# Normalising x on ScalarE one chunk ahead, with the bias tables left to GpSimd

**Trace summary.** One profiled execution on the slowest core, in us unless ns is written; L12 is line 12 of the kernel. 1 busy time (PEld: TensorE's weight loads), 2 busy tenths in 40 slices (PEclk: granted clock), 3 DMA queues, 4 the chain that ended last, 5 costly groups with the idle time before them and its releaser, 6 DMA issues. The chain is left out here.

```text
span 1552.5 us, 34013 instructions
## 1 busy us (share of the span) xinstructions
PE 1384.9 (89%) x12848; PEld 931.6 (60%) x12848; DVE 1093.6 (70%) x2581; ACT 881.5 (57%) x1252; POOL 473.5 (30%) x399
## 2 busy tenths in 40 slices
PE   1787359999999999899999999689999999999967
PEld 1666124444344344344444443489999999999967
DVE  3454889998899899899999980156666665665635
ACT  2233007776677677677777778345565555565532
POOL 7742215777654224400000000112222122122215
PEclk8788559999999999999999999899999999999989
DMA  3574452644436765523333100676565565565685
GB/s 110 176 203 176 95 168 74 94 98 104 92 80 172 195 195 135 156 54 49 48 49 42 14 9 12 249 226 153 149 162 152 150 162 151 150 163 149 152 215 188
DMA packets 201824, 200.68 MB, mean 129 GB/s; under 512 B 83823, under 2 KB 174625, under 8 KB 200515
## 3 DMA queue, kind: packets, MB, share of 16 engines
q1 hardware_dynamic: 175010, 131.53, 35.2%
q0 software_dynamic: 26656, 66.99, 14.8%
HBM read 133.89 MB, written 68.77 MB: 131 GB/s over the span
## 5 line engine op out<-in xcount | busy, mean ns | idle before, releaser
L938 ACT ACTIVATE probs<-sc 128x1024 f32<-128x1024 f32 x512 | 522.9, 1025 | 217.0 <-PE sc L854 159.7
L971 DVE CUSTOM_DVE_ANT_0 biased<-sm,bias_qk 128x512 bf16<-128x512 f32 x576 | 374.6, 689 | 44.9 <-PE sm L811 37.8
L1121 PE MATMUL gu<-w_all,x_hi 128*128 x1136 | 291.1, 329 | 1.8 <-DVE x_lo L1224 1.1
L811 PE MATMUL sm<-stack 62*128 62x512 f32 x1024 | 236.2, 457 | 39.2 <-DVE rowmax L974 18.8
L838 PE MATMUL sc<-stack 64*128 64x512 f32 x1024 | 259.1, 502 | 12.8 <-DMA stack<-maxT 12.8
L974 DVE TENSOR_REDUCE rowmax<-sm 128x1 f32<-128x512 f32 x384 | 247.5, 686 | 10.2 <-PE sm L811 4.1
L1097 POOL DMA_INDIRECT sum_dram<-ys,row_of x71 | 110.1, 1551 | 400.7 <-ACT ys L1197 400.7
L838 PEld LDWEIGHTS sc<-stack 64*128 64x128 f32 x1024 | 96.4, 185 | 221.7 <-issue 189.3
L1121 PEld LDWEIGHTS gu<-w_all,x_hi 128*128 128x128 f32 x1136 | 201.0, 189 | 2.8 <-issue 2.7
L1237 DVE TENSOR_TENSOR h_lo<-ht,h_hi 128x384 fp32r<-128x384 f32 x142 | 72.6, 553 | 158.7 <-ACT h_hi L1190 158.7
L1121 PE MATMUL gu<-w_all,x_lo 128*128 x568 | 183.5, 323 | 0.0
(11 more groups left out here) (171 smaller groups left out, 1934.3 us busy)
## 6 DMA issues: line engine op xcount, KB each, us to landing
wd_raw<-w_dn_in SPq DMA_DIRECT2D x142, 384.0 KB, 3.8
stack<-qk_dram SPq DMA_DIRECT2D x192, 128.0 KB
qk_dram<-w_gu SPq DMA_DIRECT2D x32, 512.0 KB, 3.2
w_raw<-w_gu_in POOLq DMA_DIRECT2D x8, 1408.0 KB, 6.5
w_split<-w_all POOLq DMA_DIRECT2D x4, 2816.0 KB, 12.8
w_all<-w_split POOLq DMA_DIRECT2D x4, 2816.0 KB, 24.4
xs_dram<-w_gu POOLq DMA_DIRECT2D x18, 512.0 KB, 3.1
xs<-xs_dram SPq DMA_DIRECT2D x71, 128.0 KB, 3.1
```

Of the source, the lines that this page charges most:

```text
L811: nc.tensor.matmul(sm[:, slot, :], stacks[buf][rows, 0, hp, P * j:P * j + P], stacks[buf][rows, 1, hp, HALF * half:HALF * half + HALF], st ...
L938: nc.scalar.activation(probs[:, step % 2, 2 * hp:2 * hp + 2, :], sc[:, 2 * hp:2 * hp + 2, :], ACT.Exp, scale=1.0 / SCALE_INV).then_inc(sem ...
L971: nc.vector.tensor_tensor_reduce(biased[:, slot], sm[:, slot, :], table, 1.0, LOWEST, ALU.add, ALU.max, to).then_inc(sem["ring_free"], 1)
L1121: last = nc.tensor.matmul(gu[:, 2 * j + which, 0:IC], x[:, k, :], w_all[:, bass.ds(e * (2 * GK) + at, IC)], start=(i == 0), stop=(i == 3 * ...
```

**Old kernel.**

| what | value |
|---|---|
| time, median of 3 runs | 1554.04 us (1549.27 to 1554.92) |
| the profiled execution: time / span | 1554.42 / 1552.5 us |
| busy over the span: PE / DVE / ACT / POOL | 89 / 70 / 57 / 30 % |
| mean granted TensorE clock | 0.942 |
| 0 to 20 us: PE / DVE / ACT / POOL busy | 2.34 / 7.19 / 5.86 / 13.15 us |
| 20 to 40 us, the same, and the granted clock | 5.89 / 4.67 / 2.59 / 16.90 us, 0.69 |
| 80 to 100 us, the same | 16.69 / 11.48 / 6.27 / 13.66 us, 0.91 |
| 120 to 140 us, the same | 17.21 / 8.52 / 6.97 / 4.83 us, 0.83 |
| 160 to 180 us, the same | 7.65 / 16.04 / 0.66 / 8.50 us, 0.50 |
| routing begins / attention begins (first instruction of each) | 153.39 / 166.66 us |

**Reference program.**

```python
xn = (x - mean(x)) / sqrt(var(x) + eps)          # over the 256 elements of a row
Q, K, V = xn @ Wq.T + bq, xn @ Wk.T + bk, xn @ Wv.T + bv
logits = xn @ w_router.T                          # 8 experts, top 2
# then: softmax(Q K / 4 + sigmoid(et_gate) * time_bias[...] + is_gate) @ V, out projection,
# and the two chosen experts of each token: down(silu(gate(xn)) * up(xn))
```

**Modification.** Each chunk's normalisation becomes four activations of ScalarE with a scale and a bias of each row: `rstd * x + nmr`, where `nmr = -mean * rstd` is one more small operation of VectorE. ScalarE normalises chunk c+1 at the head of chunk c. VectorE's reciprocal for chunk c+2 stands at the end of chunk c, where that for chunk c+1 stood at its head. GpSimd has no normalisation left. The memset of `v_head` goes to VectorE. The second chunk of x is loaded before the second weight matrix, and the q/k weights have a semaphore of their own, so that the first product does not wait for the v and router weights.

```diff
@@ -142,6 +142,7 @@
         vareps = sb("vareps", [P, 2, 4], FP32)
         std = sb("std", [P, 2, 4], FP32)
         rstd = sb("rstd", [P, 2, 4], FP32)
+        nmr = sb("nmr", [P, 2, 4], FP32)
         bqk = sb("bqk", [P, 4], FP32)
         bv = sb("bv", [P, D], FP32)
         rise_end = sb("rise_end", [P, 1], FP32)
@@ -179,11 +180,11 @@
 
             load(0)
             sp.dma_start(mem["ident"][:], io["ident"]).then_inc(sem["ident_loaded"], 16)
-            sp.dma_start(wqk, io["w_qk"]).then_inc(sem["weights"], 16)
-            sp.dma_start(wvr, io["w_vr"]).then_inc(sem["weights"], 16)
+            sp.dma_start(wqk, io["w_qk"]).then_inc(sem["wqk_loaded"], 16)
+            load(1)
+            sp.dma_start(wvr, io["w_vr"]).then_inc(sem["wvr_loaded"], 16)
             sp.dma_start(bqk[:], io["b_qk"]).then_inc(sem["weights"], 16)
             sp.dma_start(bv[:], io["b_v"].partition_broadcast(P)).then_inc(sem["weights"], 16)
-            load(1)
             sp.dma_start(masks, io["masks"]).then_inc(sem["masks_loaded"], 16)
             sp.dma_start(part_pick[:], io["part_pick"]).then_inc(sem["masks_loaded"], 16)
             consts = [(mem[n][:], io[n]) for n in CONSTS]
@@ -208,22 +209,12 @@
 
         @block.gpsimd
         def _(pool):
-            def normalise(c):
-                s = c % 2
-                pool.wait_ge(sem["rstd_ready"], c + 1)
-                for a in range(4):
-                    last = nc.gpsimd.tensor_scalar(mem["xn"][:, c * 4 + a, :], xbuf[:, s, a], mean[:, s, a:a + 1],
-                                                   rstd[:, s, a:a + 1], ALU.subtract, ALU.mult)
-                last.then_inc(sem["xn_ready"], 1)
-
             pool.dma_start(gates[:, 0:1], io["et_gate"].partition_broadcast(2)).then_inc(sem["gates_loaded"], 16)
             pool.dma_start(gates[:, 1:2], io["is_gate"].partition_broadcast(2)).then_inc(sem["gates_loaded"], 16)
             pool.dma_start(bias[:, 0:TBLEN], io["time_bias"]).then_inc(sem["bias_loaded"], 16)
             for side, at in enumerate((0, TBLEN - 1)):
                 pool.dma_start(bias[:, TBLEN + side:TBLEN + side + 1],
                                io["time_bias"][0:1, at:at + 1].partition_broadcast(2)).then_inc(sem["bias_loaded"], 16)
-            nc.gpsimd.memset(mem["v_head"][:], 1.0).then_inc(sem["ones_ready"], 1)
-            normalise(0)
             link, _ = linker(pool, sem["bias_chain"])
             pool.wait_ge(sem["bias_loaded"], 48)
             pool.wait_ge(sem["gates_loaded"], 32)
@@ -238,7 +229,6 @@
             link(nc.gpsimd.tensor_copy(bias_parts[:, 1], rest[:]))
             link(nc.gpsimd.tensor_tensor(bias_parts[:, 2], rest[:], bias_parts[:, 1], ALU.subtract))
             pool.dma_start(mem["bias_dram"].rearrange("c s e t -> s c e t"), bias_parts[:]).then_inc(sem["bias_stored"], 16)
-            normalise(1)
             rise = mem["bias32_dram"]
             pool.wait_ge(sem["bias32_stored"], 16)
             pool.dma_start(rise_end[:], bass.AP(rise.tensor, rise.offset + TBLEN + 1, [[0, P], [1, 1]]))\
@@ -271,15 +261,11 @@
             link(nc.gpsimd.tensor_tensor(rise_split[:, 1:2], rise_end[:], rise_split[:, 0:1], ALU.subtract))
             link(nc.gpsimd.tensor_tensor(rise_pick[:, 0:2], rise_split[:], part_pick[:], ALU.mult))
             link(nc.gpsimd.tensor_tensor(rise_pick[:, 2:3], rise_pick[:, 0:1], rise_pick[:, 1:2], ALU.add))
-            normalise(2)
             fixed_rows(nc, mem, sem, 0)
             pool.wait_ge(sem["bias_spread"], 16 * 6)
             pool.wait_ge(sem["bias_stored"], 16)
             nc.gpsimd.memset(mem["v_tail"][:], 1.0).then_inc(sem["ones_ready"], 1)
-            for c in range(3, NC):
-                normalise(c)
-                if c == 4:
-                    fixed_rows(nc, mem, sem, 1)
+            fixed_rows(nc, mem, sem, 1)
 
         @block.scalar
         def _(act):
@@ -287,6 +273,13 @@
                 act.wait_ge(sem["var_ready"], c + 1)
                 nc.scalar.activation(std[:, c % 2], vareps[:, c % 2], ACT.Sqrt).then_inc(sem["std_ready"], 1)
 
+            def normalise(c):
+                act.wait_ge(sem["nmr_ready"], c + 1)
+                for a in range(4):
+                    last = nc.scalar.activation(mem["xn"][:, c * 4 + a, :], xbuf[:, c % 2, a], ACT.Identity,
+                                                bias=nmr[:, c % 2, a:a + 1], scale=rstd[:, c % 2, a:a + 1])
+                last.then_inc(sem["xn_ready"], 1)
+
             def x_hi(c):
                 act.wait_ge(sem["tr_ready"], c + 1)
                 nc.scalar.activation(xhi[:, c % 2], tr[:], ACT.Copy).then_inc(sem["xhi_ready"], 1)
@@ -298,6 +291,10 @@
                     .then_inc(sem["logits_taken"], 1)
 
             def chunk(c):
+                if c + 1 < NC:
+                    normalise(c + 1)
+                if c == 0:
+                    act.wait_ge(sem["weights"], 32)
                 for m in range(4):
                     slot = (4 * c + m) % PSLOTS
                     act.wait_ge(sem["qk_ready"], 4 * c + m + 1)
@@ -312,14 +309,16 @@
                     if a == 0 and c + 2 < NC:
                         root(c + 2)
 
-            root(0)
-            act.wait_ge(sem["weights"], 64)
-            nc.scalar.activation(wqk_hi[:], wqk, ACT.Copy).then_inc(sem["w_hi"], 1)
-            nc.scalar.activation(wvr_hi[:], wvr, ACT.Copy).then_inc(sem["w_hi"], 1)
-            x_hi(0)
             act.wait_ge(sem["gates_loaded"], 32)
             nc.scalar.activation(sig[:, 0:1], gates[:, 0:1], ACT.Exp, scale=-1.0).then_inc(sem["sig_ready"], 1)
+            root(0)
+            normalise(0)
+            act.wait_ge(sem["wqk_loaded"], 16)
+            nc.scalar.activation(wqk_hi[:], wqk, ACT.Copy).then_inc(sem["w_hi"], 1)
             root(1)
+            x_hi(0)
+            act.wait_ge(sem["wvr_loaded"], 16)
+            nc.scalar.activation(wvr_hi[:], wvr, ACT.Copy).then_inc(sem["w_hi"], 1)
             for c in range(NC):
                 chunk(c)
 
@@ -353,7 +352,12 @@
 
             def invert(c):
                 dve.wait_ge(sem["std_ready"], c + 1)
+                if c >= 2:
+                    dve.wait_ge(sem["xn_ready"], c - 1)
                 nc.vector.reciprocal(rstd[:, c % 2], std[:, c % 2]).then_inc(sem["rstd_ready"], 1)
+                dve.wait_ge(sem["rstd_ready"], c + 1)
+                nc.vector.scalar_tensor_tensor(out=nmr[:, c % 2], in0=mean[:, c % 2], scalar=-1.0, in1=rstd[:, c % 2],
+                                               op0=ALU.mult, op1=ALU.mult).then_inc(sem["nmr_ready"], 1)
 
             def x_lo(c):
                 dve.wait_ge(sem["xhi_ready"], c + 1)
@@ -377,8 +381,6 @@
                     .then_inc(sem["v_taken"], 1)
 
             def chunk(c):
-                if c + 1 < NC:
-                    invert(c + 1)
                 take_lo(c, 0)
                 if c + 2 < NC:
                     raw_stats(c + 2)
@@ -392,16 +394,21 @@
                 take_lo(c, 3)
                 for a in range(1, 4):
                     values(c, a)
-
+                if c + 2 < NC:
+                    invert(c + 2)
+
+            nc.vector.memset(mem["v_head"][:], 1.0).then_inc(sem["ones_ready"], 1)
             raw_stats(0)
             statistics(0)
             invert(0)
-            dve.wait_ge(sem["w_hi"], 2)
-            nc.vector.tensor_tensor(wqk_lo[:], wqk, wqk_hi[:], ALU.subtract).then_inc(sem["w_lo"], 1)
-            nc.vector.tensor_tensor(wvr_lo[:], wvr, wvr_hi[:], ALU.subtract).then_inc(sem["w_lo"], 1)
-            x_lo(0)
             raw_stats(1)
             statistics(1)
+            dve.wait_ge(sem["w_hi"], 1)
+            nc.vector.tensor_tensor(wqk_lo[:], wqk, wqk_hi[:], ALU.subtract).then_inc(sem["w_lo"], 1)
+            invert(1)
+            x_lo(0)
+            dve.wait_ge(sem["w_hi"], 2)
+            nc.vector.tensor_tensor(wvr_lo[:], wvr, wvr_hi[:], ALU.subtract).then_inc(sem["w_lo"], 1)
 
             dve.wait_ge(sem["sig_ready"], 1)
             nc.vector.tensor_scalar(sig[:, 1:2], sig[:, 0:1], 1.0, None, ALU.add).then_inc(sem["sig_ready"], 1)
@@ -444,6 +451,8 @@
                     last.then_inc(sem["qk_ready"], 1)
                     if m == 1 and c + 1 < NC:
                         x_T(c + 1)
+                if c == 0:
+                    pe.wait_ge(sem["w_lo"], 2)
                 for a in range(4):
                     if 4 * c + a >= 2:
                         pe.wait_ge(sem["logits_taken"], 4 * c + a - 1)
@@ -456,7 +465,7 @@
                     last.then_inc(sem["vr_ready"], 1)
 
             x_T(0)
-            pe.wait_ge(sem["w_lo"], 2)
+            pe.wait_ge(sem["w_lo"], 1)
             for c in range(NC):
                 chunk(c)
 
@@ -1369,7 +1378,7 @@
                                     self.op[:, 2 * j % 4:2 * j % 4 + 2, 0:D], ALU.add).then_inc(sem["res_ready"], 1)
 
 
-SEMS = """ident_loaded weights masks_loaded w_hi w_lo ones_ready xn_ready rstd_ready lo_ready v_taken logits_taken
```

(1 more changed line is left out.)

**Predicted.** TensorE's waits for normalised rows and its slow pace behind them bound the projection; first product near 14 us, then chunks of 16, 71 and 9.5 us end near 111 instead of 151.5 us; 37 of 40 us kept gives 1517 us (1506 to 1531).

**Outcome.** The edit saved 2.5% of the run time.

| | before | after |
|---|---|---|
| median | 1553.46 us (4 runs, 1549.27 to 1554.92) | 1513.72 us (4 runs, 1510.93 to 1517.04) |
| ratio to before, 95% interval | 1 | 0.9749 (0.9718 to 0.978) |
| span of the profiled execution | 1552.5 us | 1509.0 us |
| busy PE / DVE / ACT / POOL | 89 / 70 / 57 / 30 % | 91 / 73 / 59 / 28 % |
| first product of the projection | 19.60 us | 14.99 us |

Of the 43.5 us between the two profiled executions, 42.5 us lie in the projection; routing, attention and experts take what they took. The next fence has the groups of instructions of the kernel after, 0 to 145 us, with the columns of rows 1. The transposes now wait 11.3 us in all instead of 49.6 us, and 10.6 us of that is the start, before the first chunk.

A forecast was written before the change was run, and what follows sets the result against it.

The forecast's parts named there:

- The quick pace: TensorE in the projection: two matmuls of 512 columns take 0.61 us when kept busy, against 1.05 us behind waits.
- The rival: Projection: TensorE stays slow, 17.8 us per chunk, stage ends near 156 us, time 1558 us; no separate chance given.
- The first product: Start of the projection: the first product begins near 14 us instead of 19.60 us.
- two reasons: Projection start: four normalisations cost 1.7 us instead of 6.4 us; the first product no longer waits for all weights.
- The first four normalisations: Projection start: they cost 1.7 us in place of GpSimd's 6.4 us.
- Chunk 0: First chunk of the projection: takes 16 us, partly at the slow pace.
- chunks 1 to 6: Projection: six chunks after chunk 0 take 71 us, at 11.8 us per chunk.
- The last value product: End of the projection: near 111 us instead of 151.5 us.
- this reserve of 3 us: Whole kernel: 37 of 40 us gained are kept, for stores and table loads crowded into less time.
- The term for later evictions: Each projection chunk: 1.5 us added because ScalarE's four activations delay evictions, the next chunk's split and values.
- the prediction's 10.3 us: TensorE per chunk at the quick pace: 24 x 0.22 us q/k, 3.6 us v and logits, 1.4 us transposes.
- the waits should go: Projection: TensorE's transposes wait 49.6 us in all for GpSimd's normalised rows; normalising a chunk ahead should remove these waits.

**Why the prediction was right.**

**The main cause.** The kernel is faster because TensorE's transposes no longer wait for normalised rows. Behind the first chunk those waits fell from 34.4 us to 0.7 us, and the time from the first product to the last of the projection from 131.9 to 94.0 us. Moving the normalisation alone to ScalarE, with the old start, gave 1513.93 us (ratio 0.9772 to the kernel before beside it), where the whole change gave 1513.72 us (0.9749). Behind the first product it is the time at which the rows are ready that mattered, not ScalarE as such: with the new start and GpSimd still normalising, but ahead of the bias tables and released two value groups earlier, the kernel took 1513.75 us (0.9778), and the products took 94.8 us. Only the first product came later there, at 18.72 instead of 14.99 us.

The removed waits were not all gained. TensorE's idle time in this stretch fell by 24.4 us, not by 33.7 us, because it now waits 9.8 us in all before the third value group of a chunk, where it waited 0.5 us.

**The lateness had two parts.** One was the queue's order: the rows of chunk 1 stood behind the bias tables, and TensorE waited 14.11 us for them; those of chunks 2 and 3 stood behind more of GpSimd's other work and cost waits of 5.30 and 3.82 us. The other was the release: from chunk 4 on GpSimd began right at the reciprocal, at the chunk's head, and its 4.83 us ended 2.8 us after TensorE had run out of work. Step by step, always with GpSimd normalising, the projection of the profiled execution ended at 151.5 us before, at 147.7 us with the new start alone (the kernel took 1546.95 us), at 128.5 us with GpSimd's order mended as well (1532.49 us), and at 113.5 us with the earlier release too (1513.75 us). So the order was worth 19.3 us and the release 15.0 us of these 38.0 us; the release alone, mended in the kernel before, was worth 13.0 us (138.5 us, 1539.15 us). The change mends the second part by a shorter operation, about 2.1 us for a chunk on ScalarE, and the first by taking the bias tables out of the way.

**The quick pace.** The prediction held that TensorE ran slowly behind each wait and would keep its pace without them. The granted clock of the product stretch rose from 0.82 to 0.96, and the same matmuls took 13.4 us less, over a third of the 37.9 us gained between the first product and the last. By the Trainium skill ("TensorE: Matmul & The Clock Gate", "What's actually happening") the array's default is half rate, and activity releases the throttle; the rows here agree, with 1.05 us behind a wait and 0.61 us in steady work for two matmuls of 512 columns. The rival, TensorE slow through the whole stage and 1558 us, did not come about.

**The terms of the sum.** The first product was forecast near 14 us and came at 14.99 us. The forecast had two reasons for it, and only one was at work. The first four normalisations took 2.07 us (forecast 1.7) in place of GpSimd's 6.37 us, 4.3 us of the 4.6 us gained. The other, that the first product no longer waits for all the weights, was worth nothing: in the kernel before, the weights were split by 14.04 us, ahead of the first transposes at 15.20 us, and in both kernels the first product stood 2.46 us behind the transposes, until VectorE had split their result. Chunk 0 took 15.7 us (forecast 16), chunks 1 to 6 took 69.2 us (71), and the last 9.1 us (9.5). The last value product ended at 109.0 us (111).

**Where it was imprecise.** Of an expected gain of 40 us the prediction kept 37, for stores and table loads crowded into less time. The trace shows 1.5 us of waits for stores, and the span fell by 43.5 us, the medians by 39.7 us. So this reserve of 3 us was not needed. The term for later evictions, 1.5 us a chunk, was near the mark: the chunk from 66.7 to 78.1 us took 11.3 us, of which TensorE was busy for 10.05 us (the prediction's 10.3 us) and idle for 1.26 us, nearly all of it before the third value group. That the later evictions are what this wait is for was not tested by itself. What the prediction did not see is that VectorE's small operations were held up by GpSimd in chunks 0 and 2: TensorE waited 3.31 and 2.39 us there before the third value group, against 0.6 to 1.5 us in chunks 1, 3, 4 and 5. For chunk 0 this was tested: with GpSimd's four operations on the bias tables moved to chunk 2, the wait in chunk 0 fell to 0.22 us and that in chunk 2 rose to 4.98 us. For chunk 2 it is read from the trace, where the small operations end with GpSimd's memset of `v_tail` and with the cast behind it. The forecast of 71 us for six chunks had room for this loss by luck, since five of the six took 10.2 to 11.7 us and not 11.8 us.

**What it said too loosely.** It argued that with the rows normalised a chunk ahead the waits should go. The reciprocal stands at the same point of the work as before (the end of one chunk is the head of the next), so in the late chunks ScalarE starts no earlier than GpSimd did: 0.9 us behind the head of the chunk at 66.74 us, against 0.8 us for GpSimd in the chunk at 113.62 us before. What removed the wait there is the 2.1 us in place of 4.8 us. With GpSimd's 4.8 us released at that same point, 2.8 us of wait stayed.

**The start.** The reordered loads and small operations, which the prediction counted among the reasons for the earlier first product, did little by themselves: with them alone the kernel took 1546.95 us beside 1548.44 us before, ratio 0.9977 (0.9947 to 1.0006), a difference within the noise; in its profiled execution the first product moved 1.05 us and the end of the projection 3.7 us. With ScalarE's normalisation alone the first product moved 4.1 us.

**What to carry to other kernels.**

When an engine waits for another that is lightly loaded, read from the timeline what that other engine did while it was waited for, and when it was released: an order that serves the waiting engine first can give most of what a move to another engine gives (here 38.0 of the 42.5 us gained in the projection). Waits of 2.8 us and more in front of TensorE cost their own length and, in most cases here, about 2 us more in a lower clock; cutting them to 1.1 us in four chunks, by an earlier reciprocal alone, gained 13.0 us of the projection. Work that is taken off the path but put beside VectorE's can still hold it up.

**What the runs showed of the hardware.**

Small VectorE operations that started beside a GpSimd operation mostly ended with it. A `tensor_tensor` of 128x4 elements, both inputs in SBUF, took 0.16 us alone and 1.67 us when it started 0.12 us behind a GpSimd `tensor_tensor` of 1.77 us; with GpSimd's operations moved 23 us later, the VectorE operations that ran then took 1.77 and 1.74 us and those of the old place 0.16 us again. The rule stands in the Trainium skill ("SBUF — State Buffer", "Who interferes with whom"): VectorE instructions with two SBUF inputs contend with GpSimd instructions that read SBUF. The traces agree for these operations.

The traces also show a `tensor_scalar`, with a single input, held up by a GpSimd memset. In the kernel before, GpSimd's memset of `v_head` (until 7.88 us) and VectorE's operation for the mean overlap at the start:

```profile
4.12 3.76 POOL L225 MEMSET v_head<- 128x4368 f32 x1
...
6.33 1.58 DVE L347 TENSOR_SCALAR mean<-both_stats 128x4 f32<-128x4 f32 x1
```

Two `tensor_tensor`s just ahead of it, beside the same memset, took 0.17 and 0.15 us. With the memset moved to VectorE, as in the change, the same operation takes 0.17 us; but VectorE's own memset of 3.70 us then comes first, and the statistics begin at 5.33 instead of 4.61 us.

Not every operation was held to the end of GpSimd's. In the kernel with the bias operations moved, a VectorE operation of 128x4 that started at 38.42 us took 0.84 us and ended 1.7 us before the GpSimd `tensor_scalar` of 128x1024 that had started at 38.13 us. No run took GpSimd's work away altogether, so what its removal would bring was not measured.

A wait of 2.8 us in front of TensorE was followed by the slow pace in some chunks and not in others of the same kernel: two matmuls of 512 columns right behind the transposes took 1.20 us after one and 0.70 us after the next. Behind all eight waits of 1.1 us, in two kernels, such a pair took 0.70 to 0.72 us. What decides between the two at 2.8 us was not tried.
